# Stage borders of a two-layer hybrid network: norms inside the neighbouring stages, softmax weights on GpSimd, the result stored by tile pairs

## The edit

The load and norm stages are no stages of their own any more. Tile 0 of each sequence and the constants are loaded first and the rest behind them; the delta-rule stage normalises the two tiles, and the other fourteen inside rounds -2 and -1. Its weights, and those of the MLP, are loaded inside it. The norm of the MLP's groups 0 and 2 runs in the last two delta-rule rounds, that of groups 1 and 3 at the head of the MLP stage. The expert stage's first norm and transposes run at the end of the MLP stage, and its own are replaced by semaphore credits. In the softmax core GpSimd takes reciprocal (as a power of -1) and product of the weights from VectorE. The last stage stores each pair of tiles as it is finished.

```diff
 def load_phase(c):
...
+            e.dma_start(x[:, :, 0, :], rows[:, :, 0, :]).then_inc(loaded, 16)
             e.dma_start(c.const[:, :], c.dram["consts"]).then_inc(loaded, 16)
-            e.dma_start(c.x[:, :, :], c.dram["x"].rearrange("b (t p) d -> p (b t) d", p=P)).then_inc(loaded, 16)
-            e.wait_ge(loaded, 32)
+            for b in range(B):
+                e.dma_start(x[:, b, 1:TPB, :], rows[:, b, 1:TPB, :]).then_inc(others, 16)
...
-def gdn_norm_phase(c, st, x1, nT, w):
...
+class RowNorm:
...
+    def statistics(self, e, k):
+        done = self.total(k)
+        for i in self.tiles(k):
+            e.bn_stats(self.stats[:, i, :], self.src[:, i, :]).then_inc(self.s_stat, 1)
+        e.wait_ge(self.s_stat, done)
+        for i in self.tiles(k):
+            e.bn_aggr(self.mv[:, i, :], self.stats[:, i, :]).then_inc(self.s_mean, 1)
+        e.wait_ge(self.s_mean, done)
+        e.tensor_scalar(self.cols(self.ve, k), self.cols(self.mv[:, :, 1], k), 1e-5, None, ALU.add).then_inc(self.s_var, 1)
+    def deviation(self, e, k):
...
+        e.tensor_tensor(self.cols(self.rstd, k), self.cols(self.ve, k),
+                        self.c.neg_half[:, 0:n * (hi - lo)].rearrange("p (b t) -> p b t", b=n), ALU.pow).then_inc(self.s_rs, 1)
+    def apply(self, e, k):
...
+            e.tensor_scalar(self.dst[:, i, :], self.src[:, i, :], self.mv[:, i, 0:1], self.rstd[:, i:i + 1],
+                            ALU.subtract, ALU.mult).then_inc(self.s_out, 1)
...
+FRONT = ((BOTH, 0, 1), (BOTH, 1, 4), (BOTH, 4, TPB))
+HEAD, REST = ((BOTH, 0, GT),), ((BOTH, GT, TPB),)
+FIRST = (((0,), 0, TPB),)
 def gdn_phase(c, st, x1, nT, zn, w, m, loaded, others):
...
+    def pe_head(e):
+        lnm.ready(e, 0)
+        wait(e, "qGT", 2 * NUN)
+        for p in range(2):
+            for i in range(GT):
+                ins = e.transpose(ps[:, 3 + p, i * P:(i + 1) * P], zn[:, p * TPB + i, :], c.ident)
+            ins.then_inc(s["znT"], 1)
...
     def pe_round(e, n):
...
+        if n == NUN - 1:
+            pe_head(e)
...
+        if n in (-1, 0):
+            pe_rows(e, n + 2)
...
     def dve_round(e, n):
...
+        if n < 0:
+            if n == -2:
+                e.wait_ge(others, 32)
+            ln0.statistics(e, n + 3)
...
+        if n == NUN - 2:
+            e.wait_ge(s["y"], 2 * GT)
+            lnm.statistics(e, 0)
...
+        if n < 0:
+            ln0.apply(e, n + 3)
+            ln0.ready(e, n + 3)
+            ln1.statistics(e, n + 3)
...
+        if n == NUN - 2:
+            e.wait_ge(s["znT"], 5)
+            lnm.apply(e, 0)
...
+        if n < 0:
+            ln1.apply(e, n + 3)
...
 def gdn_mlp_phase(c, st, x1, zT, zn, m):
...
         @block.vector
...
+            lnm.statistics(e, 0)
+            lnm.apply(e, 0)
+            weights.quantise(e)
+            add(0)
+            add(1)
+            e.wait_ge(mlp["out"], 4)
+            lnx.statistics(e, 0)
+            add(2)
+            e.wait_ge(based, NG)
+            lnx.apply(e, 0)
+            add(3)
         @block.tensor
...
+            mlp_up(c, e, mlp, 0, 0)
             turn(0)
...
+            e.wait_ge(taken, 1)
+            mlp_up(c, e, mlp, 1, 1)
+            turn(1)
+            mlp_down(c, e, mlp, 0, 0)
+            mlp_up(c, e, mlp, 2, 2)
+            mlp_down(c, e, mlp, 1, 1)
+            e.wait_ge(taken, 2)
+            mlp_up(c, e, mlp, 3, 3)
+            mlp_down(c, e, mlp, 2, 2)
+            mlp_down(c, e, mlp, 3, 3)
+            for j in range(2):
+                lnx.ready(e, 0, GT * (1 - j))
+                transpose_group(c, e, x1, 6 + j, j).then_inc(xturned, 1)
             weights.turn(e)
...
 def experts_and_ssm_phase(c, st, zn, zT):
...
-            normal_stats(0, 0)
-            normal_stats(0, 1)
-            ln_apply(c, e, ln, 0)
-            ln_apply(c, e, ln, 1)
+            for k, v in (("stat", 2 * GT), ("mean", 2 * GT), ("var", 2), ("rs", 2), ("out", 2 * GT)):
+                e.sem_inc(ln[k], v)
...
 def fp4_phase(c, st, tag, result=None):
...
+                for i in range(NT // 2):
+                    e.wait_ge(s["out"], i + 1)
+                    e.dma_start(rows[:, 2 * i:2 * i + 2, :], c.x[:, 2 * i:2 * i + 2, :]).then_inc(s["stored"], 16)
...
 def query_attention_core(c, st, parts, v, post, qs, ks, rows, moved):
...
         @block.gpsimd
...
+            for n in range(NTT):
...
+                e.wait_ge(s["drained"], HQ * n + HQ)
+                e.tensor_tensor(rz[:, r], zs[:, r], minus[:, :], ALU.pow).then_inc(s["rz"], 1)
+                e.wait_ge(s["rz"], n + 1)
+                if n >= 3:
+                    e.wait_ge(s["pv"], n - 2)
+                e.tensor_tensor(vz[:, n % 3, :, 0:DH],
+                                v[:, n % NTL, hq * HQ * DH:(hq + 1) * HQ * DH].rearrange("p (h d) -> p h d", d=DH),
+                                rz[:, r].unsqueeze(2).broadcast_to([P, HQ, DH]), ALU.mult).then_inc(s["vz"], 1)
         @block.scalar
...
+                if t >= 2 and h == 0:
+                    e.wait_ge(s["rz"], t - 1)
...
         @block.vector
...
-                if u % HQ == 1 and u >= HQ:
-                    weight(u // HQ - 1)
-            weight(NTT - 1)
```

More of the change, by code:

```diff
@@ L160, in load_phase @@
 def load_phase(c):
-    loaded = c.sem("loaded")
+    loaded, others = c.sem("loaded"), c.sem("others")
+    x = c.x.rearrange("p (b t) d -> p b t d", b=B)
+    rows = c.dram["x"].rearrange("b (t p) d -> p b t d", p=P)
     with c.nc.Block() as block:
@@ new lines, in load_phase, with __init__, tiles, total @@
+    return loaded, others
+class RowNorm:
+    def __init__(self, c, st, name, src, dst, parts):
+        sb = lambda n, shape: st.enter_context(c.nc.sbuf_tensor(f"{name}_{n}", shape, F32))
+        self.c, self.src, self.dst, self.parts = c, src, dst, parts
+        self.stats, self.mv = sb("stats", [P, NT, 6]), sb("mv", [P, NT, 2])
+        self.ve, self.rstd = sb("ve", [P, NT]), sb("rstd", [P, NT])
+        self.s_stat, self.s_mean, self.s_var, self.s_rs, self.s_out = (
+            c.sem(f"{name}_{n}") for n in ("stat", "mean", "var", "rs", "out"))
+    def tiles(self, k):
+        rows, lo, hi = self.parts[k]
+        return [b * TPB + i for b in rows for i in range(lo, hi)]
+    def total(self, k):
+        return sum(len(self.tiles(i)) for i in range(k + 1))
+    def cols(self, t, k):
+        rows, lo, hi = self.parts[k]
+        return t.rearrange("p (b t) -> p b t", b=B)[:, rows[0]:rows[-1] + 1, lo:hi]
+    def statistics(self, e, k):
[8 more added lines that the diff above has]
+    def deviation(self, e, k):
+        rows, lo, hi = self.parts[k]
+        n = len(rows)
+        e.wait_ge(self.s_var, k + 1)
+        e.tensor_tensor(self.cols(self.rstd, k), self.cols(self.ve, k),
+                        self.c.neg_half[:, 0:n * (hi - lo)].rearrange("p (b t) -> p b t", b=n), ALU.pow).then_inc(self.s_rs, 1)
+    def apply(self, e, k):
+        e.wait_ge(self.s_rs, k + 1)
+        for i in self.tiles(k):
+            e.tensor_scalar(self.dst[:, i, :], self.src[:, i, :], self.mv[:, i, 0:1], self.rstd[:, i:i + 1],
+                            ALU.subtract, ALU.mult).then_inc(self.s_out, 1)
+    def ready(self, e, k, left=0):
+        e.wait_ge(self.s_out, self.total(k) - left)
@@ L248, in sb @@
         return st.enter_context(nc.sbuf_tensor("gdn_" + name, shape, F32))
+    ln0, ln1 = RowNorm(c, st, "ln0", c.x, x1, FRONT), RowNorm(c, st, "ln1", x1, zn, FRONT)
+    lnm = RowNorm(c, st, "m0a", x1, zn, HEAD)
+    nTb = nT.rearrange("p (b n) -> p b n", b=B)
     raw = {n: sb("raw" + n, [P, H, P]) for n in "qkv"}
@@ L297, in token, with pe_rows, act_rows, act_head @@
         return nT[:, ((n // 2) + (n % 2) * TPB) * P:((n // 2) + (n % 2) * TPB + 1) * P]
+    def pe_rows(e, k):
+        lo, hi = FRONT[k][1:]
+        ln1.ready(e, k)
+        for p in range(2):
+            wait(e, "qGT", 2 * k + p - 1)
+            for i in range(lo, hi):
+                ins = e.transpose(ps[:, 3 + p, (i - lo) * P:(i - lo + 1) * P], zn[:, p * TPB + i, :], c.ident)
+            ins.then_inc(s["znT"], 1)
+    def act_rows(e, k):
+        lo, hi = FRONT[k][1:]
+        for p in range(2):
+            wait(e, "znT", 2 * k + p)
+            e.activation(nT[:, (p * TPB + lo) * P:(p * TPB + hi) * P], ps[:, 3 + p, 0:(hi - lo) * P], ACT.Identity,
+                         bias=w["ln1"][:, 1:2], scale=w["ln1"][:, 0:1]).then_inc(s["nT"], 1)
+    def pe_head(e):
+        lnm.ready(e, 0)
+        wait(e, "qGT", 2 * NUN)
+        for p in range(2):
+            for i in range(GT):
+                ins = e.transpose(ps[:, 3 + p, i * P:(i + 1) * P], zn[:, p * TPB + i, :], c.ident)
+            ins.then_inc(s["znT"], 1)
+    def act_head(e):
+        e.wait_ge(s["mlp_in"], 64)
+        for p in range(2):
+            e.wait_ge(s["znT"], 6 + p)
+            e.activation(nT[:, p * TPB * P:(p * TPB + GT) * P], ps[:, 3 + p, :], ACT.Identity,
+                         bias=m["cols"][:, 1:2], scale=m["cols"][:, 0:1]).then_inc(s["nT"], 1)
```

(144 more changed lines are left out.)

42 lines of the change are left out of this document (18 added, 24 removed), and 2 rows, old and new, of the table s.

## What the kernel has to compute

```python
n = layernorm(layernorm(x), ln1_w, ln1_b)      # block 1: delta rule, 8 heads of 128
q, k = l2norm(silu(n @ Wq)), l2norm(silu(n @ Wk)); v = silu(n @ Wv)
o = gdn_recurrence(q, k, v, sigmoid(n @ Wa), sigmoid(n @ Wb)) @ Wo
x1 = layernorm(x) + o
x = x + x1 + gelu(layernorm(x1, ln2_w, ln2_b) @ W1 + b1) @ W2 + b2
x = x + experts(layernorm(x))                  # 32 experts, top 4
x = x + ssm(layernorm(x))
x = x + experts(layernorm(x))
x = x + linear_attention(x)                    # 8 layers
x = x + fp4_ffn(x)
# block 7: attention, 16 heads of 8; the softmax runs over the queries
scores = einsum('bthd,bshd->bhts', q, k) / sqrt(8)
post = einsum('bhts,bshd->bthd', softmax(scores, axis=-2), v)
...
x = x + fp4_ffn(x)
return x
```

## The kernel as it stood

| what | value |
|---|---|
| median time of three runs | 2401.54 us |
| time of the profiled execution | 2400.02 us |
| its span, first to last instruction | 2397.9 us |
| TensorE busy | 2076.3 us (87%) |
| VectorE busy | 1674.4 us (70%) |
| ScalarE busy | 1337.4 us (56%) |
| GpSimd busy | 585.6 us (24%) |
| mean granted TensorE clock | 0.950 |
| largest VectorE group: maxima of the softmax, 256 of 1215 ns | 298.7 us |
| largest ScalarE group: exponentials of the softmax, 256 of 1114 ns | 284.7 us |

### Profiler output for the unedited kernel

The page is one execution under the profiler, slowest core; times in us unless marked ns, Lnnn a source line. Parts: engine busy times, 40 slices in busy tenths (PEclk is TensorE's granted clock), DMA queues, the critical chain, the costliest instruction groups (busy, mean ns, idle before and its releaser), DMA issues. The chain is left out here.

```text
span 2397.9 us, 41943 instructions
## 1 busy us (share of the span) xinstructions
PE 2076.3 (87%) x15601; PEld 1257.8 (52%) x15601; DVE 1674.4 (70%) x3952; ACT 1337.4 (56%) x2250; POOL 585.6 (24%) x458
## 2 busy tenths in 40 slices
PE   3999999998789999999997999999947588888756
PEld 2677777777544445454435777777734311111434
DVE  5677777776445556556546777777788799999577
ACT  2555555553344444545435666666633499999633
POOL 2333433342200010100003555555532100000321
PEclk8899999999889999999998999999978799999978
DMA  2000000000035533434431000000000321010000
GB/s 63 12 12 12 7 12 12 12 7 12 20 82 151 145 111 99 133 91 126 136 109 46 23 23 23 23 23 23 1 1 1 110 88 36 18 36 1 20 0 18
DMA packets 95740, 112.71 MB, mean 47 GB/s; under 512 B 30459, under 2 KB 69171, under 8 KB 95539
## 3 DMA queue, kind: packets, MB, share of 16 engines
q1 hardware_dynamic: 86323, 109.77, 16.0%
q10 hardware_dynamic: 9216, 0.27, 0.2%
HBM read 99.50 MB, written 10.49 MB: 46 GB/s over the span
## 5 line engine op out<-in xcount | busy, mean ns | idle before, releaser
L2826 DVE TENSOR_REDUCE qc_mx<-ps 128x1 f32<-128x1024 f32 x256 | 298.7, 1215 | 17.7 <-PE ps L2842 17.3
L2801 ACT ACTIVATE qc_E<-ps,qc_mx 128x1024 f32<-128x1024 f32 x256 | 284.7, 1114 | 28.1 <-DVE qc_mx L2826 28.0
L1247 DVE TENSOR_TENSOR mx_sg<-mx_sg,mx_us 128x512 f32<-128x512 f32 x192 | 134.3, 700 | 229.4 <-ACT mx_us L1633 229.2
L1629 ACT ACTIVATE mx_sg<-ps 128x512 f32<-128x512 f32 x192 | 114.6, 597 | 211.3 <-PE ps L1401 211.2
L2842 PE MATMUL ps<-qa_qs,qa_ks 64*128 64x512 bf16 x512 | 155.7, 392 | 53.9 <-ACT qc_E L2801 44.4
L1401 PE MATMUL ps<-mx_zT,mx_w 128*128 128x512 f32 x384 | 198.6, 599 | 2.9 <-DMA mx_w<-in_moe_w 2.9
L1414 PE MATMUL ps<-mx_sg,mx_w 128*128 128x512 f32 x384 | 195.7, 595 | 3.0 <-DMA mx_w<-in_moe_w 2.8
L1404 PE MATMUL ps<-mx_zT,mx_w 128*128 128x512 f32 x384 | 197.6, 596 | 0.0
L2842 PEld LDWEIGHTS ps<-qa_qs,qa_ks 64*128 64x128 bf16 x512 | 28.1, 95 | 226.7 <-ACT qc_E L2801 211.0
L2851 PE MATMUL ps<-qc_E,qc_vz 128*32 128x512 f32 x1024 | 140.7, 624 | 6.2 <-DVE qc_vz L2820 3.3
L1633 ACT ACTIVATE mx_us<-ps 128x512 f32<-128x512 f32 x192 | 114.6, 597 | 50.6 <-PE ps L1404 50.5
(11 more groups left out here) (424 smaller groups left out, 4650.9 us busy)
## 6 DMA issues: line engine op xcount, KB each, us to landing
mx_cb<-mx_rows SPq DMA_DIRECT2D x64, 384.0 KB, 3.6
mx_cb<-mx_rows SPq DMA_DIRECT2D x64, 256.0 KB, 3.9
mx_w<-in_moe_w SPq DMA_DIRECT2D x96, 128.0 KB, 2.1
mx_cb<-mx_rows SPq DMA_DIRECT2D x64, 128.0 KB, 3.9
mx_w<-in_moe_w SPq DMA_DIRECT2D x96, 64.0 KB, 3.5
gdn_Ab<-gdn_blocks SPq DMA_DIRECT2D x16, 256.0 KB, 3.2
la_W<-in_la_W SPq DMA_DIRECT2D x16, 256.0 KB, 3.0
qa_qs<-qk_rows SPq DMA_DIRECT2D x8, 512.0 KB, 4.1
```

The source lines that it names most:

```text
L1247: e.tensor_tensor(sg[:, r, :], sg[:, r, :], us[:, r, :], ALU.mult).then_inc(s["au"], 1)
L1629: e.activation(sg[:, r, :], ps[:, 2 * m % 4, :], ACT.Silu).then_inc(s["silu"], 1)
L2801: e.activation(E[:, t % 3, h, :], slot(u), ACT.Exp, bias=mx[:, u % 8:u % 8 + 1], accum_out=zs[:, u % 8:u % 8 + 1]).then_inc(s["drained"], 1)
L2826: e.tensor_reduce(mx[:, u % 8:u % 8 + 1], slot(u), AX, ALU.max, negate=True).then_inc(s["mx"], 1)
```

## On the chip

The edit saved 1.2% of the run time.

The changed kernel takes 2369.59 us (median of 4 runs, 2364.06 to 2373.33), the kernel before in the same comparison 2399.68 us. The ratio is 0.9876, with a 95% interval of 0.9854 to 0.9898: 30 us or 1.2% faster, inside the 2% border and inside the predicted range, with less gain than the 41 us of the sum. One of the four runs of the kernel before took 4170.61 us, the other three 2395.58 to 2401.54 us, and the ratio goes by fast runs alone. The profiled execution took 2366.31 us, its span is 2364.5 us.

The account below looks back on a forecast made before the run. Four borders or loops, each bounded by something else: loads and norms at the start, MLP and experts, nearly full VectorE in softmax, the final store. 10 + 12 + 15 + 4 = 41 us, from 2401.5 to 2360 us, range 2344 to 2378.

Parts of the forecast that it names:

- Start: Delta-rule start: first matmul near 16 us instead of 32.31, 16 us saved, 6 taken back in two rounds; net 10 us.
- MLP and experts: MLP stage and experts' border: earlier MLP start and shorter border, less a wait and norm work given back; net 12 us.
- the wait for the second group: MLP stage: after starting with eight tiles ready, the MLP waits some 4 us for its second group.
- Softmax: Softmax core: GpSimd takes over VectorE's 22.2 us of weights with slack; two thirds come back, 15 us.
- ScalarE is then the next limit: Softmax core: with the weights off VectorE, ScalarE limits next, so two thirds of 22.2 us return.
- Store: End: storing the whole result behind a border becomes a store of the last pair; 4 us, an estimate.
- The way to be slower: Softmax loop: GpSimd's small operations delay VectorE or ScalarE, 1.5 us per tile, about 2470 us; slower by over 2%: 0.02.

## Afterwards

### Why the prediction held, and which terms were off

**The total.** The change made the kernel 30 us faster, 2399.68 to 2369.59 us, ratio 0.9876 (0.9854 to 0.9898). The main cause is that TensorE no longer stands waiting at the start: the first matmul of the delta-rule stage comes at 13.52 instead of 32.31 us, and 12.8 of these 18.8 us are still there in its last chunk. With the old load and norm stages put back the kernel took 2380.86 us, 11.3 us more. The softmax weights on GpSimd add 9.7 us in the core, 7.1 us of which are left at the end of the program, the MLP and the experts' border 6.4, the store by pairs 4.1; the last two are read from the two traces alone. The prediction, 2360 us in a range of 2344 to 2378, had the direction and the main mechanism right, but summed 41 us where the stretches give 33.4 between the profiles. That the time lies well inside the range is in part luck: two of the four terms came out at a half and at two thirds of their forecast, and the start brought 2.8 us more than its own.

**Start: forecast 16 us saved and 6 taken back, measured 18.8 and 6.0.** The forecast let the rows land at 7 to 9 us and gave two tiles some 6 us (13 to 15 us by these; 16 was written). VectorE began at 5.93 us, and the first matmul came 7.6 us later. Of the 6.0 us taken back 4.5 lie in the two rounds that took up the norm, unevenly. Round -2 became 4.8 us shorter (31.0 to 26.2 us): in the kernel before, VectorE's set-up of the stage (3.3 us from 32.77 us on) stood ahead of the first step behind the gates matmul; in the changed kernel it was done before. Round -1 became 9.3 us longer (32.4 to 41.7). There VectorE's norm work of 4.7 us stood ahead of a 0.42 us instruction that TensorE needed; TensorE waited 4.00 us, and its clock then fell to half. With that instruction moved ahead of the norm, the round took 38.6 us; the other 6.2 us by which it is longer than before stay open.

**MLP and experts: forecast 12 us, measured 6.4.** The forecast was added up from an MLP that starts 13 us earlier, 4 us of wait for its second group, 4 us won at the experts' border and 2 us given back in the last delta-rule rounds. (These make 11; 12 was written.) Three of the four terms held: 14.3 us, 3.5 us and 1.8 us. The start of the MLP is counted here from the last addition of the stage ahead to the first up matmul (16.0 us before, 1.8 us after), the border from the last matmul of the MLP stage to the first of the experts (9.3 us before, 5.8 us after; by the profile TensorE now waits there for the experts' loads). The step that failed is the wait for the second group. From the end of the first group's up matmuls (609.30 + 3.70 = 613.0 us) to the next at 620.97 us there were 8 us. The prediction cited GpSimd's stretching of VectorE's norm only as a risk for the softmax loop, and not here, where it had seen it. Eight applications took 10.30 us, 1.29 us each, about the 1.26 us of one of GpSimd's additions beside them; where GpSimd stood still, in round -1, they took 2.13 us. With the additions held until the norm was through, the applications took 2.14 us, the gap was 3.8 us, and the stage shortened by 3.9 us. That is most of the missing 5.6 us. The Trainium skill, page "SBUF — State Buffer", section "SBUF: two separate sides", says that GpSimd and some forms of VectorE's instructions take a shared port pair by an exclusive lock, held for a whole instruction; the trace agrees, one application passing for each addition.

**Softmax: forecast 15 us, measured 9.7 in the core.** Of the 22.2 us that VectorE spends on the weights, two thirds were to come back. VectorE did lose them, and GpSimd had the slack (25% busy there, and TensorE waited for it once, 2.6 us at the very end). The step that failed is "ScalarE is then the next limit". The next limit was the order of TensorE's queue: two weighings of 1.06 us stood with one score matmul pair between them, so the next scores came late, and VectorE waited 23.1 us for scores where it had waited 17.3. A tile went from 4.96 to 4.80 us, and not to the 4.69 us of its four maxima. With the second weighing moved by one score inside the blocks, the tile took 4.69 us and the core 305.4 instead of 316.6 us. So taking 22.2 us off VectorE was worth 9.7 us in the core as it was done, and 20.9 us (326.3 - 305.4) together with the new order of TensorE. The new order was not tried on the kernel before, so what it is worth with the weights left on VectorE is not shown.

**Store: forecast 4 us, measured 4.1**, by the distance from the last addition to the end (6.8 and 2.7 us).

**The way to be slower** was GpSimd holding up the softmax loop. It did not: the maximum took 1218 ns on average with GpSimd beside it and 1215 ns without. In the MLP, applications and quantiser steps of VectorE were held up, but reductions that read SBUF were not (1.37 us for two, beside an addition and without one). The maxima are reductions too, and they read PSUM; no run separates the two as the reason.

**The rest.** Stages whose code is the same moved by +3.0 us ahead of the softmax and by -2.6 us behind it. The +3.0 are within what this stretch varies: 1229.4 to 1233.7 us in the eight profiled executions. The -2.6 us belong to the softmax part, for which the prediction had no loss there: the stretch from the last maximum to the last addition took 155.9 us before and 155.9 us with the weights put back on VectorE alone, against 158.5 us in the changed kernel and 157.2 to 159.2 us in the five other executions with the weights on GpSimd. TensorE's wait for the last weights grew from 1.69 to 2.63 us, so the last weighing ends 1.0 us later behind the last maximum, and the first addition of the next stage comes 1.9 us later. The clock falls to half in this pause with either kernel, and in the 5 us from 15 us behind the last maximum on it was 0.54 in the changed kernel and 0.82 before.

### What to carry to other kernels

Work taken off the fullest engine returns only down to the next limit, and that can be the order of another engine's queue: look where the waits of the freed engine end, and move the work that delays them. When elementwise work is shared between VectorE and GpSimd, look in the trace whether VectorE's instructions are longer beside GpSimd's; here those that scale and subtract in SBUF were, and reductions were not. Let the additions that nobody waits for go second. Work that is put into rounds with idle time must stand behind the short instructions that others wait for. And what a part wins in its own loop has to be followed past the end of the loop, where its last step can stand alone on the path.

### What was not expected of the hardware

A pause of TensorE can cost twice: the wait itself, and a lower clock for the matmuls behind it. The windows of the changed kernel show it in two places; the columns are the busy us of PE, PEld, DVE, ACT and POOL, then the granted clock, the DMA share and GB/s. First round -1, in the second fence the MLP stage:

```profile
64.00:69.00 5.00, 1.15 (x15) 0.96 (x8) 4.86 (x27) 0.82 (x3) 0.28 (x2) 1.00 0.02 3
69.00:74.00 5.00, 4.84 (x33) 4.50 (x34) 1.63 (x4) 0.59 (x1) 1.37 (x1) 0.51 0.00 0
74.00:80.00 6.00, 6.00 (x36) 5.65 (x35) 2.82 (x3) 1.79 (x3) 0.00 (x0) 0.56 0.08 5
80.00:90.00 10.00, 9.51 (x61) 7.04 (x60) 9.42 (x39) 8.12 (x14) 0.00 (x0) 1.00 0.09 27
```
```profile
607.00:613.00 6.00, 4.21 (x13) 1.76 (x11) 2.78 (x18) 3.34 (x4) 1.27 (x3) 1.00 0.22 61
613.00:619.00 6.00, 0.02 (x2) 0.02 (x1) 5.24 (x5) 0.69 (x1) 5.84 (x6) 0.69 0.10 31
619.00:624.00 5.00, 4.13 (x8) 2.17 (x9) 5.00 (x5) 1.46 (x2) 4.82 (x4) 0.50 0.02 3
```

After a stretch with 1.15 of 5 us busy the granted clock was 0.51 (the 1.2 GHz level) and 0.56 in the next two, and sixteen matmuls of the inverse took 1.97 us there, against 1.14 us at full clock with the short instruction moved ahead of the norm. In the MLP the clock is 0.50 behind the gap, and the second group's up matmuls take 5.92 us, the first group's 3.70. With GpSimd's additions held until the norm was through, the shorter gap of 3.8 us brought it to 0.50 as well, and they took 6.21 us: that part of the loss did not come back. Not every fall stands behind such a pause: with the short instruction moved ahead of the norm in round -1, the clock was 0.50 from 60 to 64 us, behind 5 us in which TensorE was busy for 4.54 us.

GpSimd's power grows with its length: 0.70 us for 2 numbers a partition, 1.01 for 4, 1.32 for 6, 1.64 for 8, and 2.90 for 16, about 0.16 us for each number and 0.39 us besides (worked out from these five), which is why 64 powers of 4 cost 64.5 us where VectorE's reciprocal took 167 ns.
